# A first layer that convolves in four row phases beside ten attention tiles, tokens kept in one buffer, and an overlapped gate

### What is the reference?

```python
x = x + proj(deformable_attention(x))     # layer 0: per token and group, 9 sampled keys and values, 4 cells each
x = x + focal_modulation(group_norm(x))   # layer 1, below
x = x + mamba(center(x)); x = x + experts(norm(x))        # layer 2: two directions, then 8 experts
x = x + attention(norm(x)); x = x + experts(norm(x))      # layer 3: 4096 tokens, then 64 experts that choose 8 tokens each

# layer 1, per image; dwconv is one k*k filter per channel, zero padded
q, ctx, gates = split(norm(x) @ Wf + bf)
for level, k in enumerate((3, 5, 7)):
    ctx = gelu(dwconv(ctx, k))
    total += ctx * gates[level]
total += gelu(mean(ctx)) * gates[3]
out = layer_norm(q * (total @ Wh + bh)) @ Wp + bp
```

### What does the change do?

In the loop over three images the first layer becomes `layer1_phases`: rows are taken modulo four, 32 channels times four row phases fill the 128 partitions, and a k*k filter becomes 3k dense 128x128 products for each of 4 groups and 2 halves, on TensorE alone; the weights are laid out on the host and loaded from DRAM for every group and level. Gates are one product of 32 columns for each phase and are used by VectorE on 128x1024 at a time. The tiles beside the stages become 10, 8, 4 and 10. Tokens stay in one SBUF buffer from layer 1 to attention, in the loop and for the last image, which keeps the old convolution. The gate of layer 3's experts is unrolled over the four images with two or three buffers for most of its arrays, so that parts of neighbouring images can overlap. The semaphores of the tiles outlive their buffers, which are given back before the last image.

```diff
-BESIDE = (4, 10, 4, 14)
+BESIDE = (10, 8, 4, 10)
...
+            with nc.sbuf_tensor("tokens", [P, T, C], F32) as tokens, nc.Fori(0, B - 1) as b:
+                places = (attend.tiles((b + 1) * T + sum(BESIDE[:n]), BESIDE[n], fresh=(n == 0)) for n in range(4))
+                layer1_phases(nc, x, heads_out, tokens, first_weights, b, "", next(places))
+                layer2_mamba(nc, tokens, aps["l2a"] | tables, "", next(places))
+                layer2_experts(nc, tokens, aps["l2f"] | tables, "", next(places))
+                layer3_attention(nc, tokens, tokens_out, tables, b, "", next(places))
...
+    first_places, projection_places, *rest = more.share(5, 5, *[n / 4 for n in (6, 10, 14) for _ in range(G)], 5)
+    unit_places, tail_places = rest[:3 * G], rest[3 * G]
...
+            for level, k in enumerate(LEVELS):
+                for g in range(G):
+                    m = level * G + g
+
+                    if level and g == 2:
+                        gates(level)
+                    pe.wait_ge(S[f"taps_loaded{m % 2}"], 16 * (m // 2 + 1))
+                    pe.wait_ge(S["kept"], 2 * (g + 1) if level == 0 else 16 + 2 * (m - G + 1))
+                    for half in range(2):
+                        bank = fill(16 + 2 * m + half)
+                        for at in range(3 * k):
+                            y, xx = half * HALF + at // k, PAD - k // 2 + at % k
+                            ins = nc.tensor.matmul(bank[:], taps[m % 2][:, at, :], img[level % 2][:, g, y:y + HALF, xx:xx + W],
+                                                   start=(at == 0), stop=(at == 3 * k - 1))
+                        ins.then_inc(S["filled"], 1)
...
+        @block.gpsimd
+        def _(pool):
+            for place in first_places:
+                for third in range(3):
+                    more.pool(pool, *place, third)
+            pool.wait_ge(S["row_done"], 1)
+            pool.wait_ge(S["x_turned"], NB)
+            nc.gpsimd.tensor_tensor(xt[:], xt[:], row[:].unsqueeze(1).to_broadcast([P, T, C]), ALU.add).then_inc(S["row_added"], 1)
+            for places in (projection_places, *unit_places, tail_places):
+                for place in places:
+                    for third in range(3):
+                        more.pool(pool, *place, third)
...
+                    nc.vector.scalar_tensor_tensor(out=gated[:], in0=gate, scalar=b_gate[:, level:level + 1], in1=image,
+                                                   op0=ALU.add, op1=ALU.mult).then_inc(S["gate_used"], 1)
+                    dve.wait_ge(S["gate_used"], n + 1)
+                    nc.vector.tensor_tensor(ctx[:, g], ctx[:, g], gated[:], ALU.add).then_inc(S["gate_added"], 1)
...
+            for level in range(3):
+                for g in range(G):
+                    for place in unit_places[level * G + g]:
+                        more.vector(dve, *place)
+                    take(level, g)
...
+                norm(0)
+                norm(1)
+                top(0)
+                norm(2)
+                choose(0)
+                top(1)
+                choose(1)
+                norm(3)
+                top(2)
+                choose(2)
+                top(3)
+                choose(3)
```

More of the change, by code:

```diff
@@ L570, with __init__ @@
     CELL = 4 * 2 * HC
-    def __init__(self, nc, stack, heads_out, records, table):
-        s = Scope(nc, "att", stack)
+    def __init__(self, nc, buffers, stack, heads_out, records, table):
+        s, signals = Scope(nc, "att", buffers), Scope(nc, "att", stack)
         self.nc, self.heads_out, self.records, self.table = nc, heads_out, records, table
@@ L810, in layer0_inputs, with layer1 @@
     }
-def layer1(nc, x, heads_out, x1, out, w, b, mark, more):
+def layer1(nc, x, heads_out, tokens, w, b, mark, more):
     LEVELS = (3, 5, 7)
@@ L873, in _ @@
                 sp.dma_start(dst[:], w[name]).then_inc(consts, 16)
[L874 to L879, removed]
+            load_tokens(sp, x_tokens, x, b, x_loaded)
+            for places in (first_places, projection_places, *(part for level in level_places for part in level)):
                 for place in places:
                     more.sync(sp, *place)
[L882 to L893, removed]
         @block.tensor
@@ L928, in _ @@
                 for t in range(4):
-                    ins = nc.tensor.transpose(ps[n % 2][:, t * P:(t + 1) * P], xt[:, 4 * n + t, :], ident[:])
+                    ins = nc.tensor.transpose(ps[n % 2][:, t * P:(t + 1) * P], tokens[:, 4 * n + t, :], ident[:])
                 ins.then_inc(ps_ready, 1)
@@ L1122, in _ @@
             pool.sem_inc(row_done, -1)
-            pool.wait_ge(resid_loaded, 16 * LOADS)
-            pool.sem_inc(resid_loaded, -16 * LOADS)
-            nc.gpsimd.tensor_tensor(resid, resid, row[:].unsqueeze(1).to_broadcast([P, T, C]), ALU.add).then_inc(pool_chain, 1)
+            pool.wait_ge(x1_turned, 1)
+            nc.gpsimd.tensor_tensor(tokens[:], tokens[:], row[:].unsqueeze(1).to_broadcast([P, T, C]), ALU.add).then_inc(pool_chain, 1)
             pool.wait_ge(pool_chain, 1)
@@ L1245, in _ @@
                 for t in range(4 * n, 4 * n + 4):
-                    ins = nc.vector.scalar_tensor_tensor(out=resid[:, t, :], in0=ps[n % 2][:, t % 4 * P:(t % 4 + 1) * P],
-                                                         scalar=rstd[:, t:t + 1], in1=resid[:, t, :], op0=ALU.mult, op1=ALU.add)
+                    ins = nc.vector.scalar_tensor_tensor(out=tokens[:, t, :], in0=ps[n % 2][:, t % 4 * P:(t % 4 + 1) * P],
+                                                         scalar=rstd[:, t:t + 1], in1=tokens[:, t, :], op0=ALU.mult, op1=ALU.add)
                 ins.then_inc(dve_chain, 1)
@@ new lines, in phase_taps @@
+def phase_taps(i):
+    parts = []
+    c = np.arange(HC)
+    for level, k in enumerate((3, 5, 7)):
+        taps = i[f"L1_conv_k{level}"].reshape(k, k, C)
+        m = np.zeros((G, 3, k, 4, HC, 4, HC), np.float32)
+        for dY, source, target in itertools.product((-1, 0, 1), range(4), range(4)):
+            dy = 4 * dY + source - target + k // 2
+            if 0 <= dy < k:
+                for g in range(G):
+                    for dx in range(k):
+                        m[g, dY + 1, dx, source, c, target, c] = taps[dy, dx, g * HC:(g + 1) * HC]
+        parts.append(m.reshape(-1, P, P))
+    return np.concatenate(parts).transpose(1, 0, 2)
@@ L1264, in layer1_inputs @@
         "w_p": i["L1_conv_Wp"], "b_p": np.broadcast_to(i["L1_conv_bp"], (P, C)),
+        "phase_taps": phase_taps(i), "w_gate32": np.broadcast_to(wf[:, 2 * C:2 * C + 3, None], (C, 3, HC)), "w_row3": wf[:, 2 * C + 3][None],
+        "b_q": bf[:C].reshape(C, 1), "b_ctx": np.tile(bf[C:2 * C].reshape(G, HC).T, (4, 1)),
+        "w_h4": np.tile(i["L1_conv_Wh"].reshape(G, HC, C).transpose(1, 0, 2), (4, 1, 1)),
     }
@@ L1299, with layer2_mamba @@
 KC = 4
-def layer2_mamba(nc, x, out, w, b, mark, more):
+def layer2_mamba(nc, xt, w, mark, more):
     with ExitStack() as stack:
@@ L1358, in _ @@
         def _(sp):
[L1359 to L1362, removed]
+            for dst, name in loads:
                 sp.dma_start(dst[:], w[name]).then_inc(S["consts"], 16)
@@ L1366, in _ @@
                     more.sync(sp, *place)
[L1367 to L1371, removed]
         @block.tensor
@@ L1789, with layer2_experts @@
 NE = 8
-def layer2_experts(nc, x, out, w, b, mark, more):
+def layer2_experts(nc, xt, w, mark, more):
     with ExitStack() as stack:
@@ L2038, in layer2_experts_inputs, with layer3_attention @@
     }
-def layer3_attention(nc, x, out, w, b, mark, more):
+def layer3_attention(nc, xt, out, w, b, mark, more):
     AHEAD = 2
@@ L2264, in _ @@
             def _(sp):
-                for dst, name in ((ident, "ident"), (gate_w, "gate_w"), (gate_b, "gate_b")):
-                    sp.dma_start(dst[:], w[name]).then_inc(S["consts"], 16)
-                with sp.Fori(0, B) as b:
-                    sp.wait_ge(S["xt_free"], 1)
-                    sp.sem_inc(S["xt_free"], -1)
-                    load_tokens(sp, xt, x, b, S["x_loaded"])
-                    sp.wait_ge(S["chosen_store"], 1)
-                    sp.sem_inc(S["chosen_store"], -1)
-                    sp.dma_start(chosen[bass.ds(b, 1)].rearrange("a e n -> e (a n)"), rest[:]).then_inc(S["chosen_stored"], 16)
-                    sp.wait_ge(S["chosen_stored"], 16)
-                    sp.sem_inc(S["chosen_stored"], -16)
-                    sp.sem_inc(S["prob_free"], 1)
+                for b in range(2):
+                    load_tokens(sp, xt[b], x, b, loaded[b])
+                    if b == 0:
+                        for dst, name in ((ident, "ident"), (gate_w, "gate_w"), (gate_b, "gate_b")):
+                            sp.dma_start(dst[:], w[name]).then_inc(S["consts"], 16)
@@ L2278, in _ @@
+                for b in range(B):
+                    if b + 2 < B:
+                        sp.wait_ge(S["normed"], b + 1)
```

(173 more changed lines are left out.)

528 lines of the change are left out of this document (357 added, 171 removed).

### Where does the old version spend its time?

How to read it: one execution, slowest core, us unless ns; L and a number is a source line. 1 busy time by engine, 2 the same in 40 slices (tenths; PEclk the granted TensorE clock), 3 DMA queues, 4 the chain that set the end, 5 groups by cost and what they waited for, 6 DMA issues and landing times. The chain is left out here.

```text
span 11906.1 us, 96598 instructions
## 1 busy us (share of the span) xinstructions
PE 7525.8 (63%) x23530; PEld 4155.5 (35%) x23530; DVE 6982.7 (59%) x11301; ACT 2866.7 (24%) x8294; POOL 5518.6 (46%) x5532
## 2 busy tenths in 40 slices
PE   5050505195883485958844859588348688949647
PEld 4030303143551232435512324355123335624347
DVE  4475757485776654857766548577665484550230
ACT  2010101011440142124401421244024204504310
POOL 0566666653664575526646755266467401200000
PEclk7565656597996697978967979788679798969755
DMA  1334343412222333122223331222233300010024
GB/s 44 116 95 132 95 132 95 116 53 63 69 70 78 100 111 91 52 63 67 71 75 102 110 92 51 63 67 69 75 105 110 72 6 26 1 31 1 25 68 141
DMA packets 710080, 893.47 MB, mean 75 GB/s; under 512 B 232016, under 2 KB 540272, under 8 KB 708024
## 3 DMA queue, kind: packets, MB, share of 16 engines
q0 software_dynamic: 222912, 609.00, 16.7%
q1 hardware_dynamic: 470008, 270.46, 8.2%
q10 hardware_dynamic: 16640, 8.39, 0.2%
HBM read 768.01 MB, written 119.48 MB: 75 GB/s over the span
## 5 line engine op out<-in xcount | busy, mean ns | idle before, releaser
L651 POOL DMA_INDIRECT att_got<-table,att_rec x4626 | 4773.8, 1032 | 2978.7 <-POOLq L648 1641.9
L686 DVE TENSOR_TENSOR att_prod<-att_got,att_ps 128x2304 f32<-128x2304 f32 x256 | 653.6, 2553 | 970.8 <-DMA att_got<-table,att_rec 947.8
L711 DVE TENSOR_REDUCE att_raw<-att_prod 128x64 f32<-128x2304 f32 x256 | 1042.9, 4074 | 37.3
L2130 PE MATMUL l3a_ps_o<-l3a_E,l3a_xn 128*128 128x512 f32 x1536 | 817.9, 616 | 136.5 <-PEq L2129 136.3
L952 PE MATMUL l_ps_conv<-l_img,l_diag 128*128 128x512 f32 x1992 | 872.3, 599 | 14.6 <-PEq L949 14.6
L2117 PE MATMUL l3a_ps_s<-l3a_xT 128*128 x1536 | 816.6, 615 | 67.6 <-PEq L2116 67.6
L731 ACT ACTIVATE att_prob<-att_logit,att_top 128x9 f32<-128x9 f32 x512 | 150.4, 295 | 2634.1 <-ACTq L728 2633.8
L2168 ACT ACTIVATE l3a_E<-l3a_ps_s,l3a_shift 128x512 f32<-128x512 f32 x768 | 526.8, 686 | 594.3 <-ACTq L2166 589.5
L706 DVE TENSOR_TENSOR att_prod<-att_got,att_ps 128x2304 f32<-128x2304 f32 x256 | 653.7, 2553 | 23.1
L688 DVE TENSOR_REDUCE att_dots<-att_prod 128x72 f32<-128x2304 f32 x256 | 653.5, 2553 | 8.8
L1102 DVE SCALAR_TENSOR_TENSOR l_acc<-l_img,l_taps,l_acc 128x2048 f32<-128x2048 f32 x240 | 564.6, 2352 | 31.9 <-DVEq L1106 1.5
(11 more groups left out here) (738 smaller groups left out, 14189.7 us busy)
## 6 DMA issues: line engine op xcount, KB each, us to landing
att_got<-table,att_rec POOLq DMA_INDIRECT x4644
l3m_w<-in_l3f_weight_dram SPq DMA_DIRECT2D x32, 1024.0 KB, 7.1
table<-l0b_xt SPq DMA_DIRECT2D x96, 256.0 KB, 5.0
att_rec<-records SPq DMA_DIRECT2D x129, 154.0 KB, 2.3
records<-l0b_rec SPq DMA_DIRECT2D x12, 1232.0 KB, 9.9
table<-l0a_xt SPq DMA_DIRECT2D x32, 256.0 KB, 3.9
heads_out<-att_o SPq DMA_DIRECT2D x128, 64.0 KB
l3g_xt<-tokens SPq DMA_DIRECT2D x16, 512.0 KB, 6.0
```

The costliest lines, as they stand in the source:

```text
L651: pool.indirect_dma_start(self.got[half][:, at, :], None, self.table, bass.IndirectOffsetOnAxis(ap=self.rec[k][:, row:row + 1].bitcast(U32 ...
L686: nc.vector.tensor_tensor(by_group, keys, q.unsqueeze(2).to_broadcast([P, 2, 4 * K2, HC]), ALU.mult).then_inc(self.scored, 1)
L711: nc.vector.tensor_reduce(raw, by_group.rearrange("p g n f -> p g f n"), AX.X, ALU.add).then_inc(self.weighted, 1)
L2130: ins = nc.tensor.matmul(ps_o[:], xn[:, m, :], E[m % 4][:], start=(m == 0), stop=(m == T - 1))
```

### What were the times without the change?

| what | value |
|---|---|
| time, median of 3 (lowest, highest) | 11905.66 us (11893.4, 11917.26) |
| the profiled execution: its time, its span | 11908.07 us, 11906.1 us |
| busy: PE, DVE, POOL, ACT | 7525.8, 6982.7, 5518.6, 2866.7 us |
| one image of the loop: layer 1, mamba, experts, attention | 577, 784, 342, 669 us (from 4618 us on) |
| the last image: the same stages, no tiles | 500, 585, 224, 520 us (from 9362 us on) |
| the expert gate, four images | 354 us (from 11191 us on) |
| SP, from a stage's first token store to the next stage's first load: after layer 1, mamba, experts | 5185.64 to 5195.10, 5962.53 to 5979.61, 6311.83 to 6321.36 us |

### What was predicted before the run?

It took GpSimd's dense stream of gathers to bound the loop. Savings of 215 us per image (645 for three), about 75 in the last image and 140 in the gate made 860, so 11,050 us, range 10,900 to 11,330.

### Faster or slower?

Run time went down by 4.6%.

The kernel after takes 11,354.17 us (median of 4, 11,346.17 to 11,362.71) against 11,903.71 us for the kernel before beside it: a ratio of 0.9538 with a 95% interval of 0.9521 to 0.9554, 550 us faster. The profiled execution took 11,350.02 us; its span is 11,348.2 us.

What follows compares the result with a forecast made beforehand.

Steps and rivals of the forecast that it cites:

- The direction: Whole kernel: faster by over 0.2% with chance 0.93, within 0.2% with 0.02, slower by over 0.2% with 0.05.
- Layer 1, the step that failed: Layer 1 with six more tiles: ten at 45 us plus 80 us, 530 us for 577, 47 saved per image.
- The gain of the phase form: Layer 1: VectorE loses the tap-by-tap convolution, GpSimd no longer makes diagonals, TensorE stays near its 444 us.
- Attention: Attention stage: four tiles less leave TensorE as the bound behind two leading tiles; 590 us, 79 saved per image.
- Mamba and the experts: Mamba: two tiles less and no token load and store save 64 us; experts save about 25 at their ends.
- The gate and the last image: Expert gate overlapped: about 215 us for 354, 140 saved; last image: no stores and reloads, about 75 saved.
- The rival that the prediction named as its strongest: Layer 1: slow gathers, 62 us a tile, behind convolutions; some 930 us, kernel about 12,250; chance of slower 0.05.
- Its price of the convolution: Layer 1, in the rival's case: the convolutions take 216 us, with the tiles behind them instead of beside.

### Why was the prediction wrong?

It said 11,050 us, 860 saved, with a range that ends at 11,330; the kernel took 11,354 us, 550 saved, 24 us beyond that end. The direction, attention and the gate were right, the sizes of the loop's other stages were not.

The main cause of the measured gain is the phase form of layer 1: put alone into the old kernel, with the old share of tiles and the tokens going through DRAM, it took 283 us off (11,902 to 11,619). The overlapped gate is worth 145 us (11,499 us with the old gate put back into the new kernel). The kept tokens are left with some 149 us, by difference: the new kernel with the old share of tiles (11,325) is 294 us faster than the phase form alone, and 145 of that is the gate; no run took the kept tokens alone. The new share of tiles adds nothing: with the old one the new kernel took 11,325 us, 29 less than the kernel after.

- **Layer 1, the step that failed.** The prediction took the stage as set by GpSimd's gathers, ten tiles at 45 us and 80 us more, and so as 47 us shorter for each image; in the mean it took 4 us more than before (573 for 569). Gathers don't hold the stage: with half of them left out it took 548 us for 570 in the same image, and the kernel before already had GpSimd waiting 131.8 us for a free buffer there. TensorE's chain holds it, 316 us of convolution with a head of 153 and a tail of 101. With four tiles instead of ten the convolution stays at 316 us, and head and tail shrink to 92 and 60. The six tiles cost 102 us in that image, because their operations stand in ScalarE's and VectorE's fixed programs ahead of what TensorE needs: four such waits sum to 114 us with ten tiles and to 10 with four. Moving the tiles' operations beside the convolution (with half the gathers) took 49 us off the stage, all of it at the head; behind the convolution VectorE then had tiles left to finish, and the tail stayed. This term missed by 51 us for each image, 153 of the 310 us that are missing.
- **The gain of the phase form was looked for in the wrong place.** The prediction counted VectorE's taps and GpSimd's diagonals as work taken off; what they were worth showed on TensorE's chain. With four tiles in both forms the products take 304 us in the old and 316 in the new, while head and tail together fall from 273 to 152. In the old head VectorE stood for 47.9 us until GpSimd's diagonals were made, and the old tail had three of the four gates' products. With ten tiles the old form takes 752 us in this stage, the new one 573.
- **Attention.** 79 us predicted, 77 measured, and for the reason given: fourteen tiles at 45 us were the bound, and with ten GpSimd waits for buffers (100 us in a stretch of 450, where it was 0.6 us in 270). But this gain is a transfer: the six tiles bring attention 75 and mamba 25 us, and cost layer 1 108, all measured between the new kernel with the new and with the old share. In the old kernel the same transfer costs 182 and brings 101, and it ran 254 us slower (12,150 us).
- **Mamba and the experts.** 64 and 25 us predicted, 37 and 10 measured. A tile less gives mamba some 13 us (774 to 749 for two), not the 20 that the average of ten suggested, and the kept tokens some 11 (785 to 774), not 24. With the experts' 15 that is 42 us for each image, 126 in all. Either this or layer 1 alone is more than the 24 us by which the range was missed.
- **The gate and the last image.** 140 predicted, 145 to 148 measured; the 215 us for the overlapped gate (206 measured) stood without a sum, so part of this is luck. For the last image 75 were predicted, 52 measured.
- **The rival that the prediction named as its strongest**, a kernel of about 12,250 us because gathers stay slow beside layer 1 and the tiles come behind the convolution, did not come: gathers beside the new layer 1 took 959 ns, not 1,440, and the tiles did run beside the convolution. Its price of the convolution was too low besides: 216 us, from 360 products at the mean of one record in the trace. A 32-bit product leaves two records that overlap, 360 products took 316 us, 0.88 us each at a granted clock of 1.00. The Trainium skill ("FP8 and Floating Point Precision", section "TensorE Precision Notes") says that true 32-bit products make four passes through the array; the trace shows two records for a product, and no run here shows the passes.

The Trainium skill ("Trainium Architecture — The Big Picture", section "Inside one NeuronCore") says that each engine has an instruction stream of its own and that they meet only through semaphores. The trace agrees: TensorE stood for 42.0 us until ScalarE, whose next operation in order was a tile's exponential, came to its copy.

### What carries over to other kernels?

A filler is another stage's work put beside a stage, here the tiles. Its price depends on where it stands in each engine's order, and not on its busy time alone: put it beside the long run of the engine that bounds, as far as the filler's own engines can finish it there, and keep it out of the serial head and tail, where another engine's work on the filler becomes the bounding engine's wait. When work is moved from one stage to another, price both ends from each stage's own chain; a gain at the giving end is not a gain until the taking end is cut at the first and last instruction of the engine that bounds it. And to price a product, divide the stretch by the number of products, not by the records.

### What did the runs show of the hardware?

- The gathers that GpSimd issues slow down beside VectorE's long tap operations. With 80 of them (128x2048, SBUF to SBUF, 2,352 ns each) in layer 1, a gather took 1,440 ns on average with four tiles and 1,253 with ten; without them 966 and 959 ns, beside the same tile operations of VectorE. In attention it took 945. One trace shows that it is the taps: in layer 1 of the kernel before, the 64 of the 144 gathers that ran while a tap operation ran took 2,058 ns on average, the 80 others 946 ns, those beside the tiles' own products and sums among them. No run took the taps alone away. Gathers in order, and below them the six taps that VectorE did from 4829.08 to 4843.92 us:

```profile
4828.03 0.95 POOL L651 DMA_INDIRECT att_got<-table,att_rec  x1 [0.30 <-issue]
4829.28 2.96 POOL L651 DMA_INDIRECT att_got<-table,att_rec  x1 [0.30 <-issue]
...
4842.54 2.20 POOL L651 DMA_INDIRECT att_got<-table,att_rec  x1 [0.30 <-issue]
4845.04 0.94 POOL L651 DMA_INDIRECT att_got<-table,att_rec  x1 [0.31 <-issue]
```

```profile
4829.08 14.84 DVE L1102 SCALAR_TENSOR_TENSOR l_acc<-l_img,l_taps,l_acc 128x2048 f32<-128x2048 f32 x6
```

- TensorE's granted clock was 1.00 (the 2.4 GHz level) through the convolution, where it never paused, and 0.64 and 0.70 on average in layer 1's head and tail with ten tiles, where it stood for four long waits; with four tiles it was 0.69 and 0.80. Its busy time there was all the same about equal (50.2 and 51.4 us with ten tiles, 52.3 and 50.3 with four), so the waits cost what they last and the clock little besides.
